# A two-layer decoder on one core: a stored order for all engine queues, and a narrower expert table

### What is the reference?

```python
# layer 0: decay mixing, causal cross-attention (16 heads), 8 experts with top-1 routing + a shared expert
out = jnp.einsum('bes,st->bet', x, Wr + Wc) + bias
attn = softmax(where(causal, (q @ k.T) * inv_sqrt_d, min)); out = (attn @ v) @ Wout.T
expert_idx = jnp.argmax(x @ router_w, axis=-1); xs = x * sigmoid(max(logits))[:, None]
for e in range(n_experts):
    m = (expert_idx == e)[:, None]; xe = jnp.where(m, xs, 0.0)
    out = out + jnp.where(m, (silu(xe @ gate_w[e]) * (xe @ up_w[e])) @ down_w[e], 0.0)
# layer 1: spectral attention (fft over 16-wide heads, cumulative sum over positions, ifft),
# latent cross-attention with folded weights, ternary-weight feed-forward
values_hat = ifft(normalize(fft(q)) * cumsum(normalize(fft(kv)), axis=1)).real @ W_o.T
```

### What was edited?

Three things change. The order: `settle` and `as_late` go, and `given` runs `lay` once, with the urgency of each part read from a string of two-letter ranks, one for each part in the order of declaration. The model of `lay`: nearly all lengths, the time from the end of a part to its reader (`EDGE`), and most transfers, which were independent of one another ("AIR") and now pass one at a time over one queue ("WIRE") with 205 units behind it. The expert table: tile `n` was column `n` on every partition, and is now partition `n`.

```diff
-    EDGE = {"PE": 20, "ACT": 8, "DVE": 8, "POOL": 10, "SP": 0, "AIR": 0}
+    EDGE = {"PE": 36, "ACT": 18, "DVE": 16, "POOL": 10, "SP": 0, "AIR": 0, "WIRE": 205}
...
+    def given(self, n_banks, ranks):
+        letters = [chr(c) for c in range(35, 127) if c != 92]
+        digit = {c: n for n, c in enumerate(letters)}
+        pairs = zip(ranks[0::2], ranks[1::2])
+        return self.lay(n_banks, {k: digit[a] * len(letters) + digit[b] for k, (a, b) in zip(self.parts, pairs)})
...
-                    some.append((t if e == "AIR" else max(t, free[e]), urgency[k], k))
+                    some.append((t if e == "AIR" else max(t, free[e]), t if e == "WIRE" else urgency[k], k))
...
-    def chain(name, u, g, after, rank, pe=48, hi=60, lo=68, lo_on="DVE"):
+    def chain(name, u, g, after, rank, pe=44, hi=53, lo=60, lo_on="DVE"):
...
-        p.add("in_" + kind, 0, i, "AIR", {"h": 630, "f": 360}.get(kind, 450), [("ld_" + kind, 0, i)])
+        p.add("in_" + kind, 0, i, "WIRE", {"h": 275, "f": 100}.get(kind, 200), [("ld_" + kind, 0, i)])
...
-    p.add("tb_tile", 0, 0, "DVE", 421, [("tb_cnt", 0, 0), ("in_tab", 0, 0)], 6)
+    p.add("tb_tile", 0, 0, "DVE", 220, [("tb_cnt", 0, 0), ("in_tab", 0, 0)], 6)
...
-    p.settle(8, 11, 63)
+    p.given(8, RANKS)
     p.keep_warm(80, 0.7, 900)
...
-        row = nc.sync.value_load(k.tile_rows[0:1, n:n + 1], min_val=0, max_val=NE * REGION - P)
+        row = nc.sync.value_load(k.tile_rows[n:n + 1, 0:1], min_val=0, max_val=NE * REGION - P)
...
-            k.expert_of[n] = nc.tensor.value_load(k.tile_exp[0:1, n:n + 1], min_val=0, max_val=NE - 1)
+            k.expert_of[n] = nc.tensor.value_load(k.tile_exp[n:n + 1, 0:1], min_val=0, max_val=NE - 1)
...
-        dve.step(V.tensor_tensor(past, kc["tile_no"], each(tab.ends), ALU.is_ge))
+        dve.step(V.tensor_scalar(past, tab.ends, kc["tile_no"], None, ALU.is_le))
...
-        dve.step(V.tensor_tensor(tmp, kc["expert_no"], ex.unsqueeze(2).broadcast_to([P, NT, NE]), ALU.is_equal))
-        V.tensor_tensor(first, kc["tile_no"][:, :, 0], first, ALU.subtract)
-        dve.step(V.tensor_tensor(tmp, tmp, each(tab.cnt), ALU.mult))
...
+        dve.step(V.scalar_tensor_tensor(tmp, kc["expert_no"], ex, tab.cnt, ALU.is_equal, ALU.mult))
+        V.tensor_tensor(first, kc["tile_no"], first, ALU.subtract)
...
-        V.tensor_copy(k.tile_rows, first[0:1, :])
-        V.tensor_copy(k.tile_exp, ex[0:1, :]).then_inc(says("tb_tile"), 1)
+        V.tensor_copy(k.tile_rows, first)
+        V.tensor_copy(k.tile_exp, ex).then_inc(says("tb_tile"), 1)
```

More of the change, by code:

```diff
@@ L241, in keep_warm @@
         self.order["PE"] = order
[L243 to L267, removed]
     def lay(self, n_banks, urgency):
@@ L375, in lay_plan @@
         p.add("pt_hi", 0, n, "ACT", 60, [("in_cross" if n < 2 else "in_keys", 0, 0)], -9)
-        p.add("pt_lo", 0, n, "DVE", 70, [("pt_hi", 0, n)], -9)
+        p.add("pt_lo", 0, n, "DVE", 75, [("pt_hi", 0, n)], -9)
     early = [("pm_lo", 0, 0), ("pm_b", 0, 0)] + [("pt_lo", 0, n) for n in range(3)] + [("ctx_lo", u, 0) for u in range(FIRST)]
@@ L382, in lay_plan @@
         freed = read_out(kind, i) or [("ld", FIRST - 1, 0)]
-        p.add("ld_" + kind, 0, i, "SP", 50, freed, rank)
-        p.add("in_" + kind, 0, i, "AIR", {"h": 630, "f": 360}.get(kind, 450), [("ld_" + kind, 0, i)])
+        p.add("ld_" + kind, 0, i, "SP", 37, freed, rank)
+        p.add("in_" + kind, 0, i, "WIRE", {"h": 275, "f": 100}.get(kind, 200), [("ld_" + kind, 0, i)])
         landed = [("in_" + kind, 0, i)]
@@ L388, in lay_plan @@
             unread = early if i >= KEPT else []
[L389 to L392, removed]
+            p.add("eg_hi", 0, i, "ACT", 95, landed + unread, rank)
+            p.add("eg_lo", 0, i, "POOL", 210, [("eg_hi", 0, i)], rank)
+            p.add("ed_hi", 0, i, "ACT", 52, landed + unread, rank)
+            p.add("ed_lo", 0, i, "DVE", 64, [("ed_hi", 0, i), ("eg_lo", 0, i)] + over, rank)
         elif kind == "w":
             for m in range(3):
[L395 to L396 removed]
+                p.add("ps_hi", 0, m, "ACT", (100, 52, 16)[m], landed, rank)
+                p.add("ps_lo", 0, m, "DVE", (119, 60, 8)[m], [("ps_hi", 0, m)], rank)
         elif kind == "d":
             for m in range(2):
[L399 removed]
+                chain("pd", 0, m, landed, rank, pe=176)
         elif kind == "b":
[L401 removed]
+            chain("pb", 0, 0, landed, rank, pe=173)
         elif kind == "h":
[L403 removed]
+            p.add("hm", 0, i, "PE", 56, landed + ([("hc", 0, i - 1)] if i else []), rank, 1, ("hm_c", 0, i))
             p.add("hm_c", 0, i, "ACT", 38, [("hm", 0, i)], rank)
@@ L427, in lay_plan @@
         if u >= FIRST:
-            p.add("ld", u, 0, "SP", 45, [old("res", 2), old("rt_xs")], k)
-            p.add("ld_ctx", u, 0, "SP", 45, [("ld", u, 0)], k)
+            p.add("ld", u, 0, "SP", 37, [old("res", 2), old("rt_xs")], k)
+            p.add("ld_ctx", u, 0, "SP", 38, [("ld", u, 0)], k)
             p.add("in_ctx", u, 0, "AIR", 310, [("ld_ctx", u, 0)])
         else:
-            p.add("ld", u, 0, "ACT" if u < QUEUED else "SP", 50, [(("ld_keys", "ld", "ld_cross", "ld_const", "ld")[u], (0, 0, 0, 0, 3)[u], 0)], -9.5 + 0.01 * u)
@@ L433, in lay_plan @@
[L433 to L444, removed]
+            p.add("ld", u, 0, "ACT" if u < QUEUED else "SP", 48 if u < QUEUED else 37, [(("ld_keys", "ld", "ld_cross", "ld_const", "ld")[u], (0, 0, 0, 0, 3)[u], 0)], -9.5 + 0.01 * u)
@@ new lines, in lay_plan @@
+        p.add("in", u, 0, "WIRE", 67, [("ld", u, 0)])
+        p.add("ctx_hi", u, 0, "ACT", 20, [("in_ctx", u, 0) if u >= FIRST else ("in_keys", 0, 0), old("pv", 3)], k)
+        p.add("ctx_lo", u, 0, "DVE", 20, [("ctx_hi", u, 0)], k)
+        p.add("kv", u, 0, "PE", 61, [("ctx_lo", u, 0), ("pt_lo", 0, 2), ("in_id", 0, 0)], k, 1, ("kv_vlo", u, 0))
+        p.add("kv_khi", u, 0, "ACT", 17, [("kv", u, 0), old("sh_h", 1)], k)
+        p.add("kv_klo", u, 0, "DVE", 20, [("kv_khi", u, 0)], k)
+        p.add("kv_bd", u, 0, "POOL", 153, [("kv_klo", u, 0)], k)
@@ L445, in lay_plan @@
+        p.add("kv_vhi", u, 0, "ACT", 52, [("kv_klo", u, 0)], k)
+        p.add("kv_vlo", u, 0, "DVE", 52, [("kv_vhi", u, 0)], k)
+        p.add("turn_hi", u, 0, "ACT", 52, [("in", u, 0), old("sh", 1), old("rt")], k)
+        p.add("turn_lo", u, 0, "DVE", 60, [("turn_hi", u, 0)], k)
         p.add("proj", u, 0, "PE", 123, [("turn_lo", u, 0), ("pm_lo", 0, 0), ("pm_b", 0, 0)], k, 1, ("ln_x", u, 0))
@@ L447, in lay_plan @@
         chain("turn", u, 1, [("ln_x", u, 0)], k)
-        chain("q", u, 0, [("turn_lo", u, 1), ("pt_lo", 0, 0), old("proj", 2)], k, pe=136)
-        p.add("max", u, 0, "PE", 100, [("q_lo", u, 0), ("kv_bd", u, 0), ("in_const", 0, 0)], k, 4, [("max_v", u, g) for g in range(4)])
+        chain("q", u, 0, [("turn_lo", u, 1), ("pt_lo", 0, 0), old("proj", 2)], k, pe=131)
+        p.add("max", u, 0, "PE", 88, [("q_lo", u, 0), ("kv_bd", u, 0), ("in_const", 0, 0)], k, 4, [("max_v", u, g) for g in range(4)])
@@ L450, in lay_plan @@
         for g in range(4):
-            p.add("max_v", u, g, "DVE", 69, [("max", u, 0), old("rk_slot")], k)
-        p.add("mt", u, 0, "PE", 34, [("max_v", u, g) for g in range(4)], k, 1, ("mt_c", u, 0))
-        p.add("mt_c", u, 0, "ACT", 36, [("mt", u, 0)], k)
-        p.add("sc", u, 0, "PE", 198, [("mt_c", u, 0), ("kv_vlo", u, 0)], k, 4, [("ex_f", u, g) for g in range(4)])
+            p.add("max_v", u, g, "DVE", 60, [("max", u, 0), old("rk_slot")], k)
+        p.add("mt", u, 0, "PE", 22, [("max_v", u, g) for g in range(4)], k, 1, ("mt_c", u, 0))
@@ L455, in lay_plan @@
+        p.add("mt_c", u, 0, "ACT", 26, [("mt", u, 0)], k)
+        p.add("sc", u, 0, "PE", 204, [("mt_c", u, 0), ("kv_vlo", u, 0)], k, 4, [("ex_f", u, g) for g in range(4)])
         for g in range(4):
             two = ("pv", u, g - 2) if g > 1 else None
-            p.add("ex_h", u, g, "ACT", 60, [("sc", u, 0), two], k)
-            p.add("ex_f", u, g, "ACT", 60, [("ex_h", u, g), ("ex_l", u, g - 1) if g else old("in_sent")], k)
+            p.add("ex_h", u, g, "ACT", 49, [("sc", u, 0), two], k)
+            p.add("ex_f", u, g, "ACT", 49, [("ex_h", u, g), ("ex_l", u, g - 1) if g else old("in_sent")], k)
@@ L459, in lay_plan @@
             p.add("ex_l", u, g, "POOL", 118, [("ex_f", u, g), two], k)
             if g % 2 == 0:
-                p.add("pv", u, g, "PE", 44, [("ex_l", u, g)], k, 1, ("of", u, g // 2))
+                p.add("pv", u, g, "PE", 31, [("ex_l", u, g)], k, 1, ("of", u, g // 2))
             else:
-                p.add("pv", u, g, "PE", 44, [("ex_l", u, g), ("pv", u, g - 1)], k)
-                p.add("of", u, g // 2, "DVE", 70, [("pv", u, g), ("of", u, 0) if g > 1 else old("in_mid")], k)
+                p.add("pv", u, g, "PE", 31, [("ex_l", u, g), ("pv", u, g - 1)], k)
@@ L465, in lay_plan @@
+                p.add("of", u, g // 2, "DVE", 63, [("pv", u, g), ("of", u, 0) if g > 1 else old("in_mid")], k)
         chain("ot", u, 0, [("of", u, 0), ("of", u, 1)], k)
```

(110 more changed lines are left out.)

124 lines of the change are left out of this document (78 added, 46 removed).

### What did one profiled run look like?

The page is one execution under the profiler, slowest core; times in us unless marked ns, Lnnn a source line. Parts: engine busy times, 40 slices in busy tenths (PEclk is TensorE's granted clock), DMA queues, the critical chain, the costliest instruction groups (busy, mean ns, idle before and its releaser), DMA issues.

```text
span 633.4 us, 14254 instructions
## 1 busy us (share of the span) xinstructions
PE 560.4 (88%) x5321; PEld 437.1 (69%) x5321; DVE 477.7 (75%) x1267; ACT 372.8 (59%) x783; POOL 389.6 (62%) x467
## 2 busy tenths in 40 slices
PE   2988989897897889978787999999998989999995
PEld 1757878775664655554365888886886768889985
DVE  4897877896898745538896987686898698676675
ACT  4767676686643544436455565756665765465663
POOL 3778545598971300069999865575768553326696
PEclk9999989998998999998998999999999999999999
DMA  9321214025255232393000000112002100000001
GB/s 338 128 92 47 95 41 142 35 102 157 88 185 162 87 137 91 113 252 62 1 28 3 2 1 2 34 18 51 2 1 51 39 15 1 2 1 2 1 3 67
DMA packets 23696, 42.37 MB, mean 67 GB/s; under 512 B 3834, under 2 KB 18172, under 8 KB 23612
## 3 DMA queue, kind: packets, MB, share of 16 engines
q1 hardware_dynamic: 19900, 35.74, 17.2%
q0 software_dynamic: 3072, 4.20, 3.2%
q10 hardware_dynamic: 656, 1.52, 0.7%
HBM read 32.15 MB, written 10.35 MB: 67 GB/s over the span
## 4 chain that ended last, share of the span: by engine, by line
PE 53%; DVE 15%; POOL 10%; ACT 6%; issue 5%; DMA 2%; SPq 0%; POOLq 0%; DVEq 0%
PE bank L1069 9%; PE bank L1070 8%; PE bank L1071 8%; PE bank L1454 7%; PE bank L1076 5%; PE bank L1211 4%; DVE first L1921 2%; DVE first L1760 2%; DMA wide<-in_fold 1%; DVE stats L1853 1%; POOL first L2219 1%; DVE wide L1760 1%; PE bank L1132 1%; ACT first L1579 1%; PE bank L1281 1%
## 5 line engine op out<-in xcount | busy, mean ns | idle before, releaser
L1760 DVE TENSOR_TENSOR first<-bank,first 128x512 f16<-128x512 f32 (+2 forms) x127 | 69.6, 566 | 12.9 <-ACT first L1626 4.0
L2219 POOL TENSOR_TENSOR first<-first 128x512 f16<-128x512 f32 x44 | 53.9, 1228 | 26.4 <-ACT first L1647 21.6
L1069 PE MATMUL bank<-wide,first 128*128 (+4 forms) x199 | 54.7, 285 | 17.2 <-DVE wide L1760 7.7
L1076 PE MATMUL bank<-c_first,first 128*128 128x128 f32 (+1 forms) x318 | 53.3, 283 | 7.2 <-ACT first L1579 2.1
L1070 PE MATMUL bank<-wide,first 128*128 (+4 forms) x199 | 54.7, 284 | 0.0
L1071 PE MATMUL bank<-wide,first 128*128 (+4 forms) x199 | 54.0, 284 | 0.0
L1076 PEld LDWEIGHTS bank<-c_first,first 128*128 128x128 f32 (+1 forms) x318 | 36.1, 141 | 16.6 <-ACT first L1579 3.9
L2242 POOL DMA_INDIRECT wide<-made_rows,made_at x8 | 13.2, 1644 | 52.8 <-DMA made_rows<-first 51.0
L1069 PEld LDWEIGHTS bank<-wide,first 128*128 128x128 f16 (+1 forms) x199 | 19.8, 101 | 28.1 <-issue 18.8
L2197 POOL TENSOR_TENSOR first<-first,minus_half 128x2 f32<-128x2 f32 x30 | 23.4, 781 | 23.5 <-DVE first L1859 23.3
L1639 ACT ACTIVATE first<-bank 128x512 f16<-128x512 f32 x44 | 26.3, 597 | 17.6 <-PE bank L1281 9.7
(11 more groups left out here) (466 smaller groups left out, 2093.7 us busy)
## 6 DMA issues: line engine op xcount, KB each, us to landing
wide<-in_fold SPq DMA_DIRECT2D x8, 992.0 KB
wide<-in_expert SPq DMA_DIRECT2D x8, 768.0 KB
wide<-in_ternary SPq DMA_DIRECT2D x8, 384.0 KB
first<-sent_rows SPq DMA_DIRECT2D x20, 128.0 KB, 2.1
made_rows<-first SPq DMA_DIRECT2D x20, 128.0 KB, 1.8
x_mid<-first SPq DMA_DIRECT2D x7, 256.0 KB, 2.3
first<-in_x SPq DMA_DIRECT2D x4, 256.0 KB, 2.8
wide<-x_mid SPq DMA_DIRECT2D x4, 256.0 KB, 2.9
```

Of the source, the lines that this page charges most:

```text
L1069: mm(o, lhs[0], rhs[0], start=start, stop=False)
L1076: last = nc.tensor.transpose(view[0:m, c0:c0 + n], src, kc["identity" if dt == F32 else "identity_bf"][0:n, 0:n])
L1760: return V.tensor_tensor(lo, whole, hi, ALU.subtract)
L2219: G.tensor_tensor(B.pl[r], B.pf, B.ph[r], ALU.subtract).then_inc(says("ex_l"), 1)
```

### How long did it take before?

| | before |
|---|---|
| median of 3 runs | 633.05 us (631.97 to 635.38) |
| profiled execution, its time | 634.75 us |
| its span | 633.4 us |
| mean granted TensorE clock | 0.982 |
| busy: PE, DVE, ACT, POOL | 560.4, 477.7, 372.8, 389.6 us |
| chain that ended last, by engine | PE 53%, DVE 15%, POOL 10%, ACT 6%, issue 5%, DMA 2% |

### What happened to the run time?

Change in run time: -3.5%.

The changed kernel took 612.1 us (median of four, 610.8 to 612.5) against 634.2 us for the kernel before in the same four comparisons: a ratio of 0.9647, 95% interval 0.961 to 0.968, or 22 us less. The profiled execution took 610.82 us, its span 609.5 us, its mean granted clock 0.990 (0.982 before); other executions at 0.981 and 0.982 had spans of 611.2 and 610.4 us, so the clock accounts for about 2 us at most.

What follows compares the result with a forecast made beforehand. TensorE was taken as the busiest queue, its own matmuls filling about 531 of 633.4 us, so only 102 us of gaps and filler could shrink: 633 - 22 (order) - 1 (table) = 610 us, range 596 to 626.

Steps and rivals of the forecast that it cites:

- 22 from the order: All queues: a searched order recovers about a third of the 67 us of TensorE gaps and filler not estimated as fixed.
- 1 from the table: Expert table on VectorE: of 2.4 us saved by the rewritten code, about 1 us lies on the path.
- gaps and filler: TensorE waiting, or running matmuls that only keep the array running: 102 us, the only time said able to shrink.
- the 67 us held to be recoverable: TensorE: what 102 us of idle and filler time leaves after 13 for start, 7 for tail, some 15 for changeover.
- a term put at nothing: TensorE, whole kernel: the kernel's own matmuls fill about 531 us, and none of that was expected to shrink.
- the first gap: Start of the kernel: TensorE idles 12.8 us of the first 16 waiting for first loads; stays nearly whole.
- the changeover to layer 1: Passage to the second layer: some 15 us estimated as fixed, other gaps there fillable by a better order.
- the other stretches named: TensorE idle 11.8 us between 160 and 240, 6.4 between 260 and 300, 4.7 between 300 and 320; fillable.
- 2.4 us saved: Expert table code on VectorE: from 5.9 us to about 3.5, handling 8 columns in place of 184.
- an order that blocks: In-order queues: a part at the head blocks ready ones, adding 8 us, 641 us; chance of slower 0.06.

### Why was the prediction right in size and wrong in place?

**The main cause.** The new order of the queues makes the gain: with the old table put back, the new order alone took 612.4 us, against 634.6 for the kernel before (19.7 us by the ratio); the new table alone, on the old order, took 632.1 us (1.8 us). And the order is better because it was searched over truer lengths. A long search (about 80,000 plans) over the old lengths gave 635.7 us, no gain. The new lengths under the old short procedure (eleven plans from each of 96 starts) gave 622.4. The new lengths under a long search gave 612.1 with the stored ranks, and 615.8 with others from the same search that had given nothing on the old lengths. All three runs on the new lengths hold the new table, so about 1.8 us of each gain is the table's. Each of these runs is one order; two orders whose plans end within 1 us of each other ran 3.7 us apart, well below the 12 to 22 us gained.

**The size, in part by luck.** Forecast were 610 us, 22 from the order and 1 from the table; measured 612.1, with 19.7 and 1.8. But the 22 were to come from gaps and filler alone, a third of the 67 us held to be recoverable. In the profiled executions gaps and filler shrank by 13.6 us, from 102.4 to 88.8, a fifth of the 67. The other 10.3 us came from a term put at nothing, the time that the needed matmuls fill; too much in the one was made good by the other. That a search would recover a third was an estimate, and a search by itself is worth nothing here (635.7 us on the old lengths). The prediction named the new waits and the shared wire only as what the order was found against. The new lengths are what made the search pay, and the transfers' share is not small: with the new engine lengths and the old transfer times, the one order of the short procedure took 634.1 us, where with the new transfer times it took 622.4.

**The step that failed: what shrinks, and where.** The prediction let only gaps and filler shrink; it held the first gap as nearly whole and looked for the gain around the table and the changeover to layer 1.
- Gaps and filler gave 6.2 us in layer 0, 5.5 from the table to the first gather of layer 1, and 1.9 in layer 1. Only the second is a place named: in the last 29.1 us before the table gaps and filler did not shrink (8.2 us before, 8.7 after), and layer 0's gain lies earlier.
- The changeover behind the first gather gave nothing: in its first 46 us gaps and filler went from 23.3 to 25.6 us.
- The first gap did stay nearly whole. TensorE's idle time in the first 16 us fell from 12.8 to 7.0 us, with 1.5 us of filler new in them, but over the first 32 us gaps and filler together fell only from 16.3 to 14.3.
- In the other stretches named, which hold different work in the two kernels, idle time fell from 11.8 to 9.4 us between 160 and 240, from 4.7 to 1.2 between 300 and 320, and rose from 6.4 to 9.9 between 260 and 300.
- Layer 1, from its first gather to the end, became shorter by 10.9 of the 23.9 us, and 9.0 of these are needed matmuls that fill less: about half of it because the last product that prepares layer 1's folded weights moved ahead into the expert tiles.
- With filler counted as busy, TensorE's busy time is broken by 106 idle stretches in the trace before and by 76 in the trace after: 39 and 30 in layer 0, 22 and 15 in the expert tiles, 45 and 31 in layer 1. What closed are many small stretches in all stages.

**A floor that was none.** In the prediction the needed matmuls were taken to fill 531 us whatever the order, and gaps and filler to be all that can shrink. Filler grew, from 29.4 to 32.9 us. The same 5,205 matmuls filled 531.0 us before, 520.7 after, and 522.9 with the new order and the old table, at a clock of 0.983 against 0.982 before. In a running group a matmul of 128x256 starts every 0.11 us and each is shown as 0.27 us long, so a group's last matmul stands 0.16 us beyond the pace. Two that follow each other, in the trace before:

```profile
177.76 0.27 PE L1071 MATMUL bank<-wide,first 128*128 128x256 f16 x1
177.87 0.27 PE L1069 MATMUL bank<-wide,first 128*128 128x256 f16 x1
```

My reading is that this tail counts as busy wherever TensorE then waits, and disappears where the next group follows at once. With the new order and the old table there are 71 idle stretches in place of 106; 35 tails of 0.16 us would be 5.6 us, an estimate, of the 8.1 us by which the busy time shrank. The rest is not explained. The Trainium skill, "Perfetto Trace Analysis", section "Identifying the Most-Contended Engine", says that the busy share of matmuls is a poor measure of the distance to the limit, because they are pipelined, and to go by the floating-point work done against the peak and by the busy share of weight loads instead. The traces agree as to the weight loads, which moved little: they were busy 437.1 us before and 438.4 with the new order and the old table.

**The table.** 2.4 us saved was forecast for the table's code, and 6.1 to 3.7 us was measured. Part of that agreement is chance: under the old order alone the new table code lasted 4.8 us, and under the new order the old code lasted 5.5 (179.71 to 185.17), so like for like it is 1.3 and 1.8 us. The rest is how long two operations in it were held up, which is told below.

**Slower after all.** The forecast gave 6 in 100 to an order that blocks because real lengths differ from the plan. A plan that the chip does not keep exists: the order found by the long search over the old lengths promised 9.3 us and gave none, and the one found with the old transfer times made a plan of 608.7 us and a run of 634.1. The order here was found with the new lengths, and its plan of 591.2 us ran in 612.1.

### What carries over to other kernels?

Where every queue has a fixed order that comes from a plan, measure the lengths again before searching longer (635.7 us for a long search over old ones, 622.4 for a short one over new ones): keep apart how long a part occupies its engine and how long until its reader can start, and let transfers share a wire. Replay an old and a new order with the same lengths, fillers included, before believing that a shorter plan is a shorter run. And don't take TensorE's busy time as fixed: cut two traces at the same events, take the filler out, and compare stages.

### What did the runs show that was not expected?

VectorE operations on 8 columns, usually 0.15 us, sometimes lasted until a GpSimd operation ended. In the kernel with the new table on the old order, the timeline of VectorE has:

```profile
181.49 0.15 DVE L2027 TENSOR_REDUCE fifth<-fifth 128x1 f32<-128x8 f32 x1
181.68 2.37 DVE L2028 SCALAR_TENSOR_TENSOR fifth<-fifth 128x8 f32<-128x8 f32 x1
```

and that of GpSimd in the same stretch:

```profile
182.37 1.65 POOL L2256 TENSOR_TENSOR wide<-wide 128x768 bf16<-128x768 bf16 x1
```

The operation of 2.37 us ends at 184.05, that of GpSimd at 184.02. In the kernel after, the table's first operation is one of 1.41 us (180.06 to 181.47), and the operation that took 2.37 us is short again. VectorE, then GpSimd:

```profile
182.09 0.23 DVE L2029 SCALAR_TENSOR_TENSOR fifth<-fifth 128x8 f32<-128x8 f32 x1
180.26 1.17 POOL L2308 TENSOR_TENSOR first<-first 128x512 f16<-128x512 f32 x1
```

GpSimd's ends at 181.43, and GpSimd then runs nothing until the table is done. So each of the two operations was long beside an elementwise GpSimd operation (2.37 and 1.41 us) and short without one: 0.23 us above, and for the first operation 0.43 us in the kernel with the new table on the old order:

```profile
180.63 0.43 DVE L2022 TENSOR_SCALAR fifth<-fifth 128x8 f32<-128x8 f32 x1
```

The Trainium skill, "SBUF — State Buffer", section "Who interferes with whom", describes a port pair that VectorE and GpSimd share: where an instruction of VectorE uses it, whichever of the two engines issues first has it for its whole instruction, and the other is blocked. The ends here agree with it. The recorded starts are the other way round: VectorE's stand 0.69 and 0.20 us before GpSimd's and VectorE still waits. Until just before its elementwise operation GpSimd had been issuing an indirect transfer both times, and what that adds is open. For a plan it means that the length of a small part depends on what another queue runs beside it, which a table of fixed lengths can't hold; it may be part of the 8 to 16 us by which the chip ended behind the orders replayed with the new lengths.
